# Attention's undivided sums kept features first, divided in the last stage

## What was changed

`attend` no longer transposes or divides. ScalarE copies the sums of a chunk into one of two buffers, and five DMAs store four heads' feature rows and the four denominator rows. At the start of `layers` all denominators are loaded as 128 x 1024, inverted, split into two float32r parts and stored. In `combine`, TensorE spreads the reciprocals of a chunk over the 256 features by two products with a constant 0/1 matrix, in place of eight transposes, and VectorE multiplies.

```diff
 def attend(...)
-            do("step", 9); do("out", -1); do("step", 10); do("unit", 58); do("step", 11); do("weigh", 2)
+            do("step", 9); do("step", 10); do("unit", 58); do("step", 11); do("weigh", 2)
...
         def _(sp):
             def out(G, c):
-                sp.wait_ge(otok_ready.sem, otok_ready.at(G, c + 1))
-                sp.dma_start(o_v[:, G // NGROUP, G % NGROUP, c],
-                             otok[:, c % 2].rearrange("p t h d -> p t (h d)")).then_inc(o_stored[c % 2].sem, 16)
+                b, first = G // NGROUP, G % NGROUP * GH
+                sp.wait_ge(os_ready.sem, os_ready.at(G, c + 1))
+                for j in range(GH):
+                    sp.dma_start(o_v[:, b, first + j, c], os_[j * VW:j * VW + A_HD, c % 2])\
+                      .then_inc(o_stored[c % 2].sem, 16)
+                sp.dma_start(den_v[first:first + GH, b, c], os_[A_HD::VW, c % 2]).then_inc(o_stored[c % 2].sem, 16)
...
             def around(do):
-                do("row_out", 1); do("out", -3); do("row_out", 2); do("out", -2); do("out", -1); do("load", 1)
-                do("row_out", 3); do("out", 0); do("item_out", -1); do("row_out", 4); do("keep", 0)
+                do("row_out", 1); do("row_out", 2); do("out", -1); do("out", 0); do("load", 1); do("out", 1)
+                do("row_out", 3); do("item_out", -1); do("row_out", 4); do("out", 2); do("keep", 0)
...
         def _(act):
             def raw_out(G, c):
                 act.wait_ge(pv_done.sem, pv_done.at(G, last_step[c] + 1))
-                act.wait_ge(otr_done.sem, otr_done.at(G, c))
-                act.activation(os_[:, :], ot[:, :], ACT.Copy).then_inc(os_ready.sem, 1)
+                act.wait_ge(o_stored[c % 2].sem, o_stored[c % 2].at(G, 16 * (GH + 1) * (c // 2)))
+                act.activation(os_[:, c % 2], ot[:, :], ACT.Copy).then_inc(os_ready.sem, 1)
...
         def _(dve):
-            def out(G, c):
...
-                dve.reciprocal(rden[:, :, :], tr[:, :, :, A_HD]).then_inc(rden_ready.sem, 1)
...
-                dve.tensor_tensor(out=otok[:, c % 2].rearrange("p t h d -> p (t h) d"),
...
-                                  op=ALU.mult).then_inc(otok_ready.sem, 1)
...
         def _(pe):
-            def out(G, c):
...
-                for t in range(TPC):
-                    mm = pe.transpose(bank("out", G, c)[:, t * P:(t + 1) * P],
-                                      os_[:, t * P:(t + 1) * P], ident[:, :])
-                mm.then_inc(otr_done.sem, 1)
 def layers(...)
         def _(sp):
+            def den_load(B, l, b, c, more):
...
+                sp.dma_start(gl[:, :, :].rearrange("p k n -> p (k n)"), den_v).then_inc(den_in, 16)
+            def den_store(B, l, b, c, more):
...
+                sp.wait_ge(den_split, 2)
+                for h, part in enumerate((u_hi, u_lo)):
+                    sp.dma_start(rden_v[h * P:(h + 1) * P],
+                                 part[:, :, :].rearrange("p k n -> p (k n)").bitcast(F32)).then_inc(rden_stored, 16)
...
         def _(act):
             def squares(B, l, b, c, more):
+                if B == 0 and c == 0:
+                    act.wait_ge(den_split, 2)
+                    act.wait_ge(rden_stored, 32)
...
         def _(dve):
+            dve.wait_ge(den_in, 16)
+            dve.reciprocal(gl[:, :, :], gl[:, :, :]).then_inc(den_inverted, 1)
+            dve.wait_ge(den_inverted, 1)
+            dve.tensor_copy(u_hi[:, :, :], gl[:, :, :]).then_inc(den_split, 1)
+            dve.wait_ge(den_split, 1)
+            dve.tensor_tensor(out=u_lo[:, :, :], in0=gl[:, :, :], in1=u_hi[:, :, :].bitcast(F32),
+                              op=ALU.subtract).then_inc(den_split, 1)
 def combine(...)
         def _(sp):
             def load(n):
                 if n:
+                    sp.dma_start(rden[s].bitcast(F32), rden_v[:, n]).then_inc(loaded[s], 16)
                     sp.dma_start(o_in[s], o_v[:, n]).then_inc(loaded[s], 16)
...
         def _(act):
             for n in range(NCHUNK):
-                act.wait_ge(turned, n + 1)
+                act.wait_ge(sc_ready, n + 1)
                 if n >= 2:
                     act.wait_ge(s_done, n - 1)
-                act.activation(o_hi[:, n % 2], otp[:, :, :], ACT.Copy).then_inc(oh_ready, 1)
+                act.activation(o_hi[:, n % 2], o_sc[:, n % 2], ACT.Copy).then_inc(oh_ready, 1)
+                act.wait_ge(turned, n + 1)
...
         def _(dve):
+            def scaled(n):
+                s = n % NS
+                dve.wait_ge(turned, n + 1)
+                if n >= 2:
+                    dve.wait_ge(oh_ready, n - 1)
+                    dve.wait_ge(ol_ready, n - 1)
+                for k in range(KT):
+                    d = dve.tensor_tensor(out=o_sc[:, n % 2, k].rearrange("p (t n) -> p t n", t=TPC),
+                                          in0=o_in[s][:, k].rearrange("p (n t) -> p t n", t=TPC),
+                                          in1=bcp[:, k].rearrange("p (n t) -> p t n", t=TPC), op=ALU.mult)
+                d.then_inc(sc_ready, 1)
...
+            scaled(0)
             for n in range(NCHUNK + 1):
+                if n + 1 < NCHUNK:
+                    scaled(n + 1)
                 if n < NCHUNK:
                     low(n)
                 if n:
                     gated(n - 1)
...
         def _(pe):
             def turn(n):
                 if n:
-                    pe.wait_ge(ol_ready, n)
+                    pe.wait_ge(sc_ready, n)
                     pe.wait_ge(g_ready, n)
-                for t in range(TPC):
-                    for k in range(KT):
-                        pe.transpose(otp[:, k, t * P:(t + 1) * P], o_in[s][:, t, k * P:(k + 1) * P], ident)
+                for k in range(KT):
+                    pe.matmul(bcp[:, k], spread[:, k], rden[s], start=True, stop=True)
```

More of the change, by code:

```diff
@@ L383, in weight_items, with attend @@
             for kind, n in (("wqkv", KT), ("w1", KT), ("wo", 1), ("w2", 1), ("rot", 2)) for k in range(n)]
-def attend(nc, qk_d, v_d, o_d, raw, split_d, kept, early):
+def attend(nc, qk_d, v_d, o_d, den_d, raw, split_d, kept, early):
     with ExitStack() as ctx:
@@ L419, in attend @@
         ntb = sb("ntb", [TASKS, CPB, P], F32R)
-        os_ = sb("os", [P, CHUNK])
-        rden = sb("rden", [P, TPC, GH])
-        otok = sb("otok", [P, 2, TPC, GH, A_HD])
+        os_ = sb("os", [P, 2, CHUNK])
         ring = ctx.enter_context(nc.psum_tensor("a_ring", [P, NB, CHUNK], F32))
@@ L427, in attend @@
         m_stored = [tally(f"m_stored{c}", 16 * NPAIR, 1) for c in range(CPB)]
-        o_stored = [tally(f"o_stored{c}", 16 * CPB // 2, 1) for c in range(2)]
+        o_stored = [tally(f"o_stored{c}", 16 * (GH + 1) * CPB // 2, 1) for c in range(2)]
         v_ready = tally("v_ready")
@@ L439, in attend @@
         os_ready = tally("os_ready", CPB, 1)
-        otr_done = tally("otr_done", CPB, 1)
-        rden_ready = tally("rden_ready", CPB)
-        otok_ready = tally("otok_ready", CPB, 1)
         small_in = tally("small_in").sem
@@ L454, in attend @@
         parts_v, v_v = group_views(qk_d, v_d)
-        o_v = o_d.rearrange("(b c t p) (g w) -> p b g c t w", p=P, t=TPC, b=BATCH, g=NGROUP)
+        o_v = o_d.rearrange("k p n -> (k p) n").rearrange("(h d) (b c n) -> d b h c n", d=A_HD, b=BATCH, c=CPB)
+        den_v = den_d.rearrange("h (b c n) -> h b c n", b=BATCH, c=CPB)
         steps = [(c, kt) for c in range(CPB) for kt in range(TPC * (c + 1))]
@@ L505, in tensor_order @@
             do("step", 16); do("unit", 64); do("step", 17); do("weigh", 6); do("unit", 65); do("step", 18)
-            do("unit", 66); do("weigh", 7); do("step", 19); do("unit", 67); do("out", 0); do("step", 20)
+            do("unit", 66); do("weigh", 7); do("step", 19); do("unit", 67); do("step", 20)
             do("step", 21); do("unit", 68); do("weigh", 8); do("step", 22); do("step", 23); do("unit", 69)
@@ L513, in tensor_order @@
             do("unit", 82); do("unit", 83); do("step", 36); do("weigh", 15); do("unit", 84); do("unit", 85)
-            do("step", 37); do("unit", 86); do("out", 1); do("step", 38); do("unit", 87); do("step", 39)
+            do("step", 37); do("unit", 86); do("step", 38); do("unit", 87); do("step", 39)
             do("weigh", 16); do("row_out", 3); do("step", 40); do("unit", 88); do("step", 41); do("weigh", 17)
@@ L521, in tensor_order @@
             do("step", 53); do("weigh", 22); do("unit", 102); do("weigh", 23); do("step", 54); do("unit", 103)
-            do("step", 55); do("weigh", 24); do("unit", 104); do("out", 2); do("step", 56); do("unit", 105)
+            do("step", 55); do("weigh", 24); do("unit", 104); do("step", 56); do("unit", 105)
             do("weigh", 25); do("step", 57); do("unit", 106); do("unit", 107); do("weigh", 26); do("step", 58)
@@ L547, in deal @@
             return to
-        program(dict(step=deal("step"), unit=deal("unit"), row_out=deal("row_out"), out=deal("out"),
```

(119 more changed lines are left out.)

## The program it belongs to

```python
xn = layernorm(x)                                   # x: 4 x 2048 x 256
q, k, v = proj(Wq, bq), proj(Wk, bk), proj(Wv, bv)  # 16 heads of 16
p = softmax(where(causal, q @ k.T * scale, -inf))   # over all 2048 keys
s = (p @ v).reshape(4, 2048, 256) @ Wo.T + bo
g = silu(ffn(xn))                                   # two layers: local attention, gated feed-forward
return x + s * g
```

## Baseline

| | before |
|---|---|
| median of 3 runs | 4491.24 us (4490.78 to 4496.64) |
| profiled execution, span | 4502.2 us |
| VectorE busy, whole span | 3480.2 us (77%) |
| TensorE busy, whole span | 4329.1 us (96%) |
| 230 to 1788 us (`attend`): TensorE, VectorE, ScalarE busy | 1536.47, 1370.76, 1203.57 us |
| 4402 to 4502.2 us (`combine`): TensorE, VectorE, ScalarE busy | 80.73, 61.15, 32.48 us |
| `combine`: share of the DMA engines, rate | 0.85, 331 GB/s |
| granted TensorE clock, `attend`, `layers`, `combine` | 0.97, 0.98, 0.91 |
| `layers`: first loads issued; ScalarE begins on the first; VectorE's first reduction | 1793.77; 1799.56; 1806.73 us |

### Its profile

One profiled execution on the slowest core, in us unless ns is written; L12 is line 12 of the kernel. 1 busy time (PEld: TensorE's weight loads), 2 busy tenths in 40 slices (PEclk: granted clock), 3 DMA queues, 4 the chain that ended last, 5 costly groups with the idle time before them and its releaser, 6 DMA issues. The chain is left out here.

```text
span 4502.2 us, 90636 instructions
## 1 busy us (share of the span) xinstructions
PE 4329.1 (96%) x31384; PEld 2927.0 (65%) x31384; DVE 3480.2 (77%) x8566; ACT 3273.4 (73%) x7769; POOL 1363.7 (30%) x1829
## 2 busy tenths in 40 slices
PE   8899999999999998799999999999999999999988
PEld 7644444444444443577777777777777777777767
DVE  7699889999988984577777777777777777777745
ACT  2268778777777777587878787776877878787853
POOL 3212222222222222333333333333333333333303
PEclk9889999999999999799999999999999999999989
DMA  8823443333433331100000000010100000000007
GB/s 289 287 42 64 76 97 75 69 55 58 81 71 65 70 62 48 52 25 20 25 20 25 15 20 24 20 52 15 69 25 20 25 20 25 17 27 16 20 18 294
DMA packets 177900, 269.93 MB, mean 60 GB/s; under 512 B 79024, under 2 KB 105264, under 8 KB 176688
## 3 DMA queue, kind: packets, MB, share of 16 engines
q1 hardware_dynamic: 173344, 260.27, 21.3%
q10 hardware_dynamic: 4112, 4.00, 0.4%
HBM read 158.25 MB, written 105.38 MB: 59 GB/s over the span
## 5 line engine op out<-in xcount | busy, mean ns | idle before, releaser
L731 ACT ACTIVATE a_pt<-a_ring 128x512 f32<-128x512 f32 (+3 forms) x2560 | 1168.6, 546 | 335.1 <-PE a_ring L848 325.4
L781 DVE TENSOR_REDUCE a_mx<-a_ring 128x1 f32<-128x512 f32 (+2 forms) x1904 | 1156.8, 667 | 86.5 <-PE a_ring L862 62.7
L1145 POOL TENSOR_TENSOR l_rn<-l_ssm,l_half 128x8 f32<-128x8 f32 x256 | 431.0, 1684 | 1133.7 <-DVE l_ssm L1403 1133.7
L862 PE MATMUL a_ring<-s_ks,s_qs 48*128 48x512 f32 (+3 forms) x2560 | 618.4, 430 | 27.8 <-PEq L136 17.2
L886 PE MATMUL a_ot<-a_pt,a_vt 128*32 128x512 f32 (+3 forms) x5120 | 608.4, 550 | 2.1 <-POOL a_pt L671 1.0
L848 PE MATMUL a_ring<-s_qs,s_ks 49*128 49x512 f32 (+3 forms) x2560 | 605.0, 440 | 1.7 <-DVE a_mx L781 0.2
L1234 ACT ACTIVATE l_pr<-l_pr,l_negm 128x256 f32<-128x256 f32 (+1 forms) x1024 | 505.3, 503 | 2.8 <-DVE l_negm L1455 2.4
L862 PEld LDWEIGHTS a_ring<-s_ks,s_qs 48*128 48x128 f32 x2560 | 299.1, 192 | 308.8 <-DVE a_mx L781 137.0
L848 PEld LDWEIGHTS a_ring<-s_qs,s_ks 49*128 49x128 f32 x2560 | 282.1, 188 | 319.8 <-DVE a_mx L781 111.9
L1250 ACT ACTIVATE l_pr<-l_pr,l_rden 128x256 f32<-128x256 f32 (+1 forms) x1024 | 456.4, 505 | 24.7 <-DVE l_rden L1463 21.8
L1152 POOL TENSOR_TENSOR l_work<-l_work,e_rot 128x512 f32<-128x512 f32 x256 | 345.7, 1350 | 306.5 <-DVE l_work L1411 306.5
(11 more groups left out here) (167 smaller groups left out, 8913.5 us busy)
## 6 DMA issues: line engine op xcount, KB each, us to landing
qk_d<-p_parts SPq DMA_DIRECT2D x16, 2048.0 KB, 10.0
s_qs<-qk_d SPq DMA_DIRECT2D x180, 128.0 KB, 6.8
s_ks<-qk_d SPq DMA_DIRECT2D x180, 128.0 KB, 9.6
e_rot<-rot_s SPq DMA_DIRECT2D x32, 512.0 KB, 3.9
x_d<-l_dx SPq DMA_DIRECT2D x32, 512.0 KB, 2.7
e_xt<-x_d SPq DMA_DIRECT2D x24, 513.0 KB, 4.9
p_x_in<-x SPq DMA_DIRECT2D x16, 512.0 KB, 8.8
x_d<-p_xt SPq DMA_DIRECT2D x16, 512.0 KB, 4.9
```

Source lines behind the costliest of these rows:

```text
L731: act.activation(pt[:, (g * STEPS + s) % NPT, 2 * piece + f, q0:CHUNK], bank("step", g, k, f)[:, q0:CHUNK], ACT.Exp).then_inc(exp_done.sem, 1)
L781: dve.tensor_reduce(mx[:, pr, f:f + 1, t, kc], ring[:, banks[f], 0:w], AX.X, ALU.max)\
L862: mm = pe.matmul(bank("unit", G, n, f)[:, 0:w], qs[rows, v, pr, q0:q0 + P], ks[rows, v, pr, kc * CHUNK:kc * CHUNK + w], start=True, stop=k ...
L1145: pool.tensor_tensor(out=rn[:, a * HEADS:(a + 1) * HEADS], in0=ssm[:, a * HEADS:(a + 1) * HEADS], in1=half[:, 0:HEADS], op=ALU.pow).then_i ...
```

## On the chip

The kernel now needs 2.3% more time.

| | before | changed |
|---|---|---|
| median | 4493.94 us (4490.78 to 4497.53, 4 runs) | 4599.61 us (4587.01 to 4605.51, 4 runs) |
| ratio | | 1.0228, 95% interval 1.0207 to 1.0249 |
| span of the profiled execution | 4502.2 us | 4585.3 us |

The account below looks back on a forecast made before the run. The prediction took VectorE to hold the attention loop and a serial loop through VectorE, ScalarE's gate and TensorE's turn to bound the last stage: 4491.2 - 40 + 4 + 42 = 4497 us, with 4473 to 4545 us holding it 8 times in 10.

Parts of the forecast that it names:

- Attention saves 40 us, because VectorE holds it: Attention loop: without the reciprocal and product, VectorE saves about 0.7 us in each of 64 group chunks, 40 us after waits.
- The layers cost 4 us more: Start of layers: added reciprocal, cast and subtraction on 1024 columns, partly in VectorE's 7 us free, cost 4 us more.
- The last stage becomes serial, 7.8 to 8.0 us a chunk instead of 5.1, and 42 us longer: Last stage: products wait for the low part behind the next scaling; 40 us over 14 repeats, 2 for the head.
- The predicted way round: Last-stage loop: scaling 1.4 us, low part 1.2, two gating operations 2.5, ScalarE's gate 1.0, turn 1.6.
- The strongest slower way, TensorE at 1.2 GHz in the last stage, about 3 us a chunk and 4538 us: Last stage: TensorE idles over 3 of 8 us; at 1.2 GHz products and turn double, about 3 us a chunk.

## Review

### Why the prediction was wrong

The forecast was 4497 us, no difference that matters; the measured time is 4599.6 us, 106 us or 2.3% above the kernel before. The main cause is the last stage, which grew from 99.6 to 179.1 us in the profiles. VectorE scales the next chunk before it takes the low part (the remainder of the float32r split) of the present one, TensorE's products wait for that low part, and they then run at half clock. With the scaling moved behind the low part and the gating, and all work kept, the stage took 128.3 us and the kernel 4541.7 us, 58 us less. Two steps of the prediction failed, one by 49 us and one by 37.5 us:

- *Attention saves 40 us, because VectorE holds it.* Wrong: VectorE is not what this stage waits for. It was busy 88% of the stage, but TensorE 99% (1536 of 1558 us). With the changed attention stage alone the kernel took 4504.5 us against 4495.4, so it lost 9 us (4 to 13). With VectorE's reciprocal and product gone and the transposes kept, it took 4497.7 us, the same as before. In a group at full clock, 2.1 us less of VectorE's work left the 94.4 us unchanged, of which TensorE was busy for 93.8 and waited 0.4 for VectorE, and 16 fewer transposes gave 93.4 us. So TensorE's own work held the stage. Its saving, 1.0 us a group or by estimate 16 us, was more than eaten by the clock: 102 to 109 us of the stage stood at 1.2 GHz in the two kernels without the transposes, 55 us before. If TensorE does half its work in that time, some 50 us more of it cost up to 25 us, an estimate that fits the 9 us lost. Why the clock falls more often there stays open.
- *The layers cost 4 us more.* This fits: 4.4 us in the profiles. The reciprocal of 1024 columns took 6.55 us, and VectorE's first reduction started at 1809.59 us instead of 1806.73.
- *The last stage becomes serial, 7.8 to 8.0 us a chunk instead of 5.1, and 42 us longer.* That it becomes serial was right, the size short by half: 10.2 us a chunk in the mean, 79.5 us more. The predicted way round, scaling, low part, gating, ScalarE's gate, turn, is the one that binds at full clock: with 24 unused products added to keep TensorE at work during the wait, the turn waited for the gate, and a chunk took 8.9 us. The scaling took 2.0 us or more, not 1.4, since each of its two products took 1.05 us (0.68 us with contiguous operands), and the turn 1.9 us, not 1.6. In the changed kernel itself another way was the longest: the 24 products at half clock took 5.4 us instead of 2.9, and the turn followed on them, 1.85 us after the gate was ready. That is the other 1.4 us a chunk, which the sum put at nothing.
- *The strongest slower way, TensorE at 1.2 GHz in the last stage, about 3 us a chunk and 4538 us.* It came, but was given as the rival instead of the likeliest case, and its price was too high: only the products took nearly twice as long, while the turn ran at a granted clock of 1.00, and part of the products' time lay beside the gating. It cost 1.4 us a chunk. Had this rival been the forecast, 4538 us would still have been 62 us short. The profile before hinted at the clock: after idle stretches of 5.85 and 3.54 us at the head of this stage, 8 transposes took 1.94 us instead of 1.09. The new wait, 3.2 us, comes in every chunk.

The Trainium skill, "TensorE: Matmul & The Clock Gate", section "HAM oscillation — how this bites in real kernels", describes such a pattern: a loop in which every pass waits for the DMA of its operands is throttled again in each pass, and the cure is a loop that keeps the array at work. Here the wait is for VectorE, and the trace agrees: filling it with products that nobody uses raised the stage's granted clock from 0.69 to 0.93 and shortened it from 179.1 to 160.8 us.

Of the gap between the timed difference (106 us) and that of the profiled executions (83 us), the attention stage explains some 9 us: alone it costs that in the timed runs, while in the profiles it ends 0.8 us earlier. The rest was not split between the stages.

### What to carry to other kernels

Before an operation is put into a software-pipelined loop, write the order on each engine down and follow one item through it: what waits behind the new operation counts more than its duration. A busy share of 88% does not show that an engine holds a stage, least of all beside one of 99%; a group or chunk at full clock, compared with and without the work in question, shows it. And where TensorE gets waits or loses small work, count the clock too: here the attention stage, with less to do, cost 9 us more.

### What the runs showed of the hardware

- A VectorE product of 128x512 float32, one input in PSUM, took 0.68 us with contiguous operands and 1.05 us with a step of four columns (16 bytes) in both inputs. The Trainium skill, "SBUF — State Buffer", section "Door 1: The DMA port swizzle", says that consecutive accesses within a 16-byte line run at full bandwidth, and that each access which crosses to a new line pays a penalty. A step of 16 bytes crosses each time, and the trace agrees with its 0.37 us; how it divides between the SBUF and the PSUM input was not tried.
- VectorE's reciprocal of 128x1024 float32 took 6.55 us, 6.4 ns a column, while the subtraction of the same size took 1.23 us and the cast 0.69 us.
- Extra TensorE work made a stage faster: with 24 unused products a chunk, the last stage's granted clock was 0.93 instead of 0.69 and the stage took 160.8 us instead of 179.1 (one profile each).
- Removing four transposes in each group chunk went with more half-clock time in the attention stage: 102 and 109 us in two kernels without them, 55 and 78 us in two with them. Over the whole kernel the granted clock was 0.964 to 0.968 in the ten runs with only the attention stage changed, and 0.970 to 0.976 in the 29 runs with transposes. The ring of PSUM banks and one wait of ScalarE changed with them.
